# Perceiver front end: grouped return of distances, alternating products, statistics by quarters, weight transfers on one queue

**Profile.** One profiled execution on the slowest core, in us unless ns is written; L12 is line 12 of the kernel. 1 busy time (PEld: TensorE's weight loads), 2 busy tenths in 40 slices (PEclk: granted clock), 3 DMA queues, 4 the chain that ended last, 5 costly groups with the idle time before them and its releaser, 6 DMA issues.

```text
span 872.3 us, 15942 instructions
## 1 busy us (share of the span) xinstructions
PE 733.6 (84%) x5566; PEld 566.5 (65%) x5566; DVE 659.8 (76%) x1419; ACT 412.3 (47%) x814; POOL 441.9 (51%) x377
## 2 busy tenths in 40 slices
PE   4994736630968999999999999989889999999998
PEld 2773212110646786678877788778668878878987
DVE  5663949789778789998789989798998797444342
ACT  2663636430135554355454556743446445554533
POOL 6000000000126676779868898677678968443443
PEclk9998979775979999999999999999999999999999
DMA  6566927541611410211111111111022121000000
GB/s 192 181 182 145 282 61 211 181 157 59 197 34 37 134 37 25 62 38 37 38 37 38 37 50 38 26 36 38 25 86 85 39 85 50 1 25 1 25 25 25
DMA packets 79121, 66.76 MB, mean 77 GB/s; under 512 B 22955, under 2 KB 66502, under 8 KB 79046
## 3 DMA queue, kind: packets, MB, share of 16 engines
q1 hardware_dynamic: 59382, 50.15, 20.0%
q10 hardware_dynamic: 19664, 15.63, 5.6%
HBM read 51.42 MB, written 13.11 MB: 74 GB/s over the span
## 4 chain that ended last, share of the span: by engine, by line
PE 46%; DVE 18%; issue 6%; POOL 2%; ACT 2%; DVEq 0%; POOLq 0%; ACTq 0%
PE bank L1189 9%; PE bank L978 7%; PE bank L979 6%; PE bank L980 6%; DVE d_acc L1782 3%; PE bank L1177 3%; PE bank L1121 3%; PE bank L1133 2%; DVE d_xc L1799 2%; DVE d_y L1819 2%; PE bank L1250 1%; PE bank L1251 1%; PE bank L1252 1%; DVE d_zs L1792 1%; PE bank L999 1%
## 5 line engine op out<-in xcount | busy, mean ns | idle before, releaser
L1782 DVE SCALAR_TENSOR_TENSOR d_acc<-bank,cw,d_acc 128x504 f32<-128x504 f32 (+2 forms) x192 | 140.7, 733 | 41.0 <-ACT d_acc L1394 35.7
L1554 POOL TENSOR_TENSOR d_steps<-d_da_s,tri 128x1024 fp32r<-128x1024 f32 x64 | 125.1, 1955 | 22.8 <-DVE d_da_s L1744 22.8
L1189 PE MATMUL bank<-w_out,d_yg 128*128 128x256 f32 x512 | 128.3, 394 | 0.0
L1575 POOL TENSOR_TENSOR d_yg<-d_y,d_zs 128x512 f32<-128x512 f32 x64 | 84.0, 1313 | 83.7 <-DVE d_y L1819 83.6
L1541 POOL MEMSET d_gate<- 128x4 f32 x1 | 0.1, 110 | 209.1 <-POOLq L311 209.1
L1566 POOL TENSOR_TENSOR d_M<-d_decay,d_G 128x512 f32<-128x512 f32 x64 | 87.8, 1372 | 34.2 <-PE bank L1177 16.5
L1189 PEld LDWEIGHTS bank<-w_out,d_yg 128*128 128x128 f32 x512 | 92.6, 191 | 14.4
L1595 POOL TENSOR_TENSOR d_steps<-d_th,d_steps 128x256 fp32r<-128x256 f32 x72 | 52.9, 757 | 72.2 <-ACT d_steps L1490 70.2
L1394 ACT ACTIVATE d_acc<-bank,cb,cw 128x512 f32<-128x512 f32 x64 | 49.7, 777 | 82.0 <-PE bank L980 81.9
L792 PE MATMUL bank<-cr,ident 128*128 128x512 f32 (+1 forms) x52 | 34.5, 751 | 54.5 <-ACT w_in L671 36.9
L1585 POOL TENSOR_TENSOR d_accq<-d_accq,d_ysq 128x512 f32<-128x512 f32 x60 | 79.2, 1320 | 0.1
(11 more groups left out here) (285 smaller groups left out, 1877.2 us busy)
## 6 DMA issues: line engine op xcount, KB each, us to landing
cr<-in_ctx_dram SPq DMA_DIRECT2D x32, 512.0 KB, 4.8
d_w_tile<-w_low SPq DMA_DIRECT2D x64, 256.0 KB, 2.7
cr<-in_L_attn_W_in_dram ACTq DMA_DIRECT2D x16, 256.0 KB, 4.1
w_low<-a_ct ACTq DMA_DIRECT2D x16, 256.0 KB, 4.8
w_in<-e_pair SPq DMA_DIRECT2D x16, 256.0 KB, 3.7
e_pair<-cr ACTq DMA_DIRECT2D x9, 256.0 KB, 2.4
e_pair<-a_ct ACTq DMA_DIRECT2D x9, 256.0 KB, 2.8
X<-in_x_dram SPq DMA_DIRECT2D x4, 512.0 KB, 6.5
```

The costliest lines, as they stand in the source:

```text
L1189: mm = pe.matmul((p_o0, p_o1)[t // 2][:, half(t)], lhsT=yg[:, i % 2, P * t:P * t + P], rhs=w_out[:, c, :], start=(c == 0 and t % 2 == 0), ...
L1554: pool.tensor_tensor(steps[:, i % 2], da_s[:, g % 2, :, 2 * c:2 * c + 2].rearrange("p q (h o) -> p q h o", o=1).broadcast_to([P, 2 * GT, 2 ...
L1575: pool.tensor_tensor(yg[:, i % 2], y1[:, i % 2], zs[:, i % RING], ALU.mult).then_inc(sm["yg_done"], 1)
L1782: ins = v.scalar_tensor_tensor(a, p_x[:, :].rearrange(AL, t=T)[:, :, 0:T - back], cw[:, i % CT, k:k + 1], a, ALU.mult, ALU.add)
```

**Starting point.**

| what | value |
|---|---|
| median of 3 runs | 874.84 us |
| profiled execution, its time | 874.06 us |
| its span in the profile | 872.3 us |
| PE busy | 733.6 us, 84% |
| DVE busy | 659.8 us, 76% |
| ACT busy | 412.3 us, 47% |
| POOL busy | 441.9 us, 51% |
| mean granted TensorE clock | 0.939 of full speed |

**Task.**

```python
def _align_one(small, large):
    D = _pairwise_euclidean(small, large)      # sqrt(max(aa + bb - 2 a @ b.T, 0))
    R = _dtw_cost(D)                           # R[i,j] = D[i,j] + min(up, left, diag)
    i_idx, j_idx, valid = _backtrack(R, T_small, T_large)
    contrib = small[i_idx] * valid[:, None]
    return jnp.zeros((T_large, d)).at[j_idx].add(contrib)
...
x = _layernorm(x)      # the rows that the distances are taken of
...
conv(xBC, conv_w) + conv_b; y * D_param; norm_w * rmsnorm(y) @ W_out; W1, b1, W2, b2, Ws1, bs1, Ws2, bs2
```

**Change tried.** The last two tiles of distances are copied from one SBUF tile to the other, without DRAM, a row of a batch and a block at a time (16 transfers, four of them from ScalarE's queue); the first 14 come back in three groups of 5, 5 and 4 tiles. The first slots wait by block instead of by quarter of the rows. The two batches of a tile alternate in the products. The statistics of the tokens are made by quarters, and the first loads are ordered to match. SyncE issues all loads and stores of the weight pieces, three pieces before each pair of look-up copies. Small weights are loaded as rows and turned by TensorE, and ScalarE scales `w_out` and copies `later` and `sel` in place of VectorE.

```diff
+            skip = tb("skip", [CT, 2])
...
+            rows = sqd[0:CT + 1, :, :].rearrange("c q (u p) -> c (q u) p", p=P)
...
+            def copy_rows(engine, n, blocks):
+
+                for g in blocks:
+                    for b in range(PAIR):
+                        row = 32 * QUAD[g] + n * PAIR + b
+                        engine.dma_start(Dk[row:row + 1, CHUNK * g:CHUNK * g + T, :],
+                                         ds[T * b:T * b + T, n % 2, BI * g:BI * g + BI]).then_inc(dist_in[g], 16)
...
+            groups = ((0, 5), (5, 10), (10, NT - 2))
+            straight = NT - groups[-1][1]
...
+                        n = 0
+                        n += ld(rows[0:CT + 1, 0:TAPS, :].rearrange("c k p -> c (k p)"),
+                                conv_w.rearrange("(c p) o k -> c (p o k)", p=P))
+                        n += ld(rows[0:CT + 1, TAPS, :], conv_b.rearrange("(c p) -> c p", p=P))
+                        n += ld(rows[0:CT, TAPS + 1, :], norm_w.rearrange("(c p) -> c p", p=P))
+                        n += ld(rows[0:E, TAPS + 2, :], b1)
+                        n += ld(rows[E:E + 1, TAPS + 2, :], bs1.rearrange("(o h) -> o h", o=1))
+                        n += ld(skip[:, :], D_param.rearrange("(c h) -> c h", h=2))
                         for r in range(0, G3, E + 1):
                             n += ld(b_raw[r:r + E, :], b2)
                             n += ld(b_raw[r + E:r + E + 1, :], bs2.rearrange("(o d) -> o d", o=1))
+                        yield
...
+                        yield
+                        for part in range(W_PARTS):
+                            q = slice(CT // W_PARTS * part, CT // W_PARTS * (part + 1))
+                            n += ld(w_out[:, q, :], W_out.rearrange("(c p) n -> p c n", p=P)[:, q, :])
+                            yield
+                        assert n == N_W
+
+                    def store(n):
+
+                        sp.wait_ge(a_root, n + 1)
+                        sp.dma_start(dist_rows[n * P:n * P + P, :], ds[:, n % 2, :]).then_inc(dist_out[n % 2], 16)
+
+                    def reload(first, end):
...
+                        for par in range(2):
+                            sp.wait_ge(dist_out[par], 16 * len(range(par, end, 2)))
                         for g in range(BLOCKS):
-                            first = CHUNK * g + quarter * q
-                            sp.dma_start(Dk[32 * QUAD[g]:32 * QUAD[g] + 32, first:first + quarter, :],
-                                         dist[:, quarter * q:quarter * q + quarter, BI * g:BI * g + BI]
-                                         ).then_inc(dist_in[q], 16)
-                    assert weights() == N_W
+                            sp.dma_start(Dk[32 * QUAD[g] + PAIR * first:32 * QUAD[g] + PAIR * end, CHUNK * g:CHUNK * g + T, :],
+                                         dist[PAIR * first:PAIR * end, :, BI * g:BI * g + BI]).then_inc(dist_in[g], 16)
+
+
+                    tokens(0)
+                    load(0)
+                    load(1)
+                    tokens(1)
+                    load(2)
+                    tokens(2)
+                    load(3)
+                    tokens(3)
+                    for n in range(NT):
+                        if n + CR < NT:
+                            load(n + CR)
+                        if n < NT - straight:
+                            store(n)
+                        else:
+                            sp.wait_ge(a_root, n + 1)
+                            copy_rows(sp, n, range(BLOCKS) if n < NT - 1 else range(2))
+                        for first, end in groups:
+                            if n == end + (0 if end == NT - straight else 1):
+                                reload(first, end)
...
-                    with sp.Fori(0, CHUNKS // 2) as c:
-                        look_ups(c * 2, 2)
-                    assert CHUNKS % 2 == 1
+                    def load_piece(i):
+                        dst, sem_ = piece_views(i)[0], raw_in[i % RAW]
+                        src = W_in.rearrange("(c p) n -> p c n", p=P)
+                        if i >= RAW:
+                            sp.wait_ge(w_diff, i - RAW + 1)
+                        if i < IN_PIECES:
+                            c, o = piece_columns(i)
+                            sp.dma_start(dst, src[:, c, o:o + PIECE]).then_inc(sem_, 16)
+                        elif i == IN_PIECES:
+                            sp.dma_start(dst.rearrange("p (c n) -> p c n", c=KC), src[:, :, 2 * INNER:PROJ]).then_inc(sem_, 16)
...
+                    def store_piece(i):
+                        _, upper, lower = piece_views(i)
+                        sp.wait_ge(w_lower, i + 1)
+                        if i < IN_PIECES:
+
+                            c, o = piece_columns(i)
+                            which, first = o // INNER, o % INNER // P
+                            sp.dma_start(w_low[first:first + PIECE // P, :, which, c, :].rearrange("u p n -> p u n"),
+                                         lower.rearrange("p (u n) -> p u n", n=P)).then_inc(low_out[i % 4], 16)
+                        elif i > IN_PIECES:
+                            e = i - IN_PIECES - 1
+                            sp.dma_start(e_pair[e, :, :, 0, :].rearrange("a p d -> p a d"),
+                                         upper.bitcast(F32).rearrange("p (a d) -> p a d", a=2)).then_inc(up_out[i % 2], 16)
+                            sp.dma_start(e_pair[e, :, :, 1, :].rearrange("a p d -> p a d"), lower.rearrange("p (a d) -> p a d", a=2)).then_inc(low_out[i % 4], 16)
...
+                    def pieces():
+                        for i in range(PIECES):
+                            store_piece(i)
+                            if i + RAW < PIECES:
+                                load_piece(i + RAW)
+                            yield
+
+                    sp.wait_ge(a_mm, NT)
+                    for i in range(RAW):
+                        load_piece(i)
+                    sp.wait_ge(s_const, 1)
+                    work, small = pieces(), weights()
+                    for c in range(0, CHUNKS - 1, 2):
+                        for _ in range(3):
+                            next(work, None)
+                        next(small, None)
+                        look_ups(c, 2)
                     look_ups(CHUNKS - 1, 1)
-                    sp.wait_ge(s_w, 16 * N_W)
-
...
-                    for t in range(NT):
-                        if t % (NT // 4) == 0:
-                            v.wait_ge(s_x[t // (NT // 4)], 16)
-                        v.bn_stats(bn_a[:, t, :], X[:, t, :]).then_inc(dve_done, 1)
-                        ch.n += 1
-                    v.wait_ge(dve_done, ch.n)
-                    for t in range(NT - 1):
-                        v.bn_aggr(mv_a[:, t, :], bn_a[:, t, :])
-                    v.bn_aggr(mv_a[:, NT - 1, :], bn_a[:, NT - 1, :]).then_inc(a_norm, 1)
-                    v.wait_ge(a_sd, 1)
-                    ch.link(v.reciprocal(rs_a[:, :], sd_a[:, :]))
+                    def statistics(q):
+                        tiles = range(NT // 4 * q, NT // 4 * q + NT // 4)
+                        v.wait_ge(s_x[q], 16)
+                        for t in tiles:
+                            ins = v.bn_stats(bn_a[:, t, :], X[:, t, :])
+                        ch.link(ins)
+                        for t in tiles:
+                            ins = v.bn_aggr(mv_a[:, t, :], bn_a[:, t, :])
+                        ins.then_inc(a_norm, 1)
+
+                    def scales(q):
+                        v.wait_ge(a_sd, q + 1)
+                        t = slice(NT // 4 * q, NT // 4 * q + NT // 4)
+                        ch.link(v.reciprocal(rs_a[:, t], sd_a[:, t]))
...
+                        early = isinstance(n, int) and 0 < n < 4
+                        if early:
+                            statistics(n)
...
+                        if early:
+                            scales(n)
...
+                    statistics(0)
+                    scales(0)
                     normalise(0, 0)
                     ahead(v, fetch, clamp)
...
-                        if s % (T // 4) == 0 and s < T:
-                            v.wait_ge(dist_in[s // (T // 4)], 16 * BLOCKS)
+                        if s % CHUNK == 0 and s < CHUNK * BLOCKS:
+                            v.wait_ge(dist_in[s // CHUNK], 16 * (len(groups) + straight * PAIR))
...
-                    for w in (cw[:, :, :], cb[:, :], cw_bc[:, :], cb_bc[:, :]):
-                        v.tensor_scalar(w, w, 0.5, None, ALU.mult)
-                    for c in range(CT):
-                        v.tensor_scalar(w_out[:, c, :], w_out[:, c, :], nw[:, c:c + 1], None, ALU.mult)
-                    v.tensor_copy(later[:, :], later_f[:, :])
-                    v.tensor_copy(sel[:, :, :], sel_f[:, :, :])
...
+                    def deviations(q):
+                        act.wait_ge(a_norm, q + 1)
+                        t = slice(NT // 4 * q, NT // 4 * q + NT // 4)
```

(120 more changed lines are left out.)

**After the run.** New time over old: 1.011, so slower.

The changed kernel takes 884.11 us (median of 14 runs, 879.29 to 888.93), the kernel before 874.67 us (14 runs). The ratio is 1.011, 95% interval 1.0091 to 1.0129: slower by 1.1%. The profiled execution took 882.63 us, its span is 880.9 us.

What follows compares the result with a forecast made beforehand. The front end was taken as one serial path (products bound by TensorE, return of the distances, slots, look-ups), whose savings move everything behind it. Gains of 9 + 5 + 1 + 12 = 27 us take 874.8 to 848 us, range 838 to 860.

Steps and rivals of the forecast that it cites:

- the return: Distances coming back before the first slot: a saved DRAM trip against fourteen or more queued issues, taken as 1 us gained.
- 9 us by alternating: Products on TensorE: alternating the two batches lets all overlap, about 0.6 us a tile, 9 us over 15 tiles.
- 5 us by quarters: Token statistics by quarters: first tile starts near 8 instead of 14.18 us, partly taken back by later quarters; 5 us gained.
- Slots, 12 us: Slots: the 12.07 us wait for ScalarE, held issuing transfers, goes; smaller waits go, a few new ones come; 12 us gained.
- After the slots, 0 us: Between slots and look-ups: VectorE loses 4.28 us of work, but eight last copies take 6 us; start hardly earlier, 0 us.
- The strongest way to end slower, 881 us: SyncE's some 130 issues starve ScalarE: slots keep 101 us, look-ups 6 us later, copies 5 us, products gain nothing; slower 0.02.
- the sum of 27 us: Whole front end: gains of 9 + 5 + 1 + 12 us, taking 874.8 to 848 us.

**Why the prediction was wrong.**

**Main cause.** The kernel became slower because of the new way in which the distances come back, above all because they come back in transfers that write only 8 to 10 partitions each. With the old way of returning them put back, and all else of the change kept, the kernel took 852.62 us instead of 884.11 us. In the profiles, 11.6 us of these 31.5 us are a later end of VectorE's last clamp, which closes the products, and 17.8 us a longer wait before the first slot of the recurrence. With that old return (all 16 tiles through DRAM, then 16 transfers), cutting its transfers into 8 partitions by 64 rows instead of 32 partitions by 16 rows lowered the rate from 216 to 82 GB/s, raised their time in the queue from 11.18 to 27.83 us and the kernel's time to 875.40 us. Four transfers of 32 partitions by 64 rows kept 191 GB/s and 856.09 us, and with the slow cut's source spread over DRAM the wait before the first slot fell only from 32.05 to 29.17 us. So neither the number of transfers nor the order in a partition nor the place in DRAM is the reason.

By the Trainium skill (SBUF — State Buffer, section Door 1: The DMA port swizzle) a transfer's rate depends on how many of 16 ports its partitions reach, all 16 together giving about 436 GB/s; an estimate from that page is 218 GB/s for 32 neighbouring partitions on 8 ports, 82 for 12 on 3, and 54 for 8 on 2. The traces agree in direction, with 216 GB/s for 32, 74 for 12 (48 to 57 in long stretches) and 48 for 8 in the changed kernel; but the old return cut into 16 transfers to 8 partitions reached 82, above the estimate for one of them. The same skill (DMA: Bandwidth & Descriptors, section Why a DMA increments its semaphore by 16 and not by 1) says that a transfer whose outermost size is 8 on both sides is given to 8 of the 16 engines; by the same rule one of 12 gets 12. An estimate by this rule of the Trainium skill alone, from the 216 GB/s, is 162 GB/s for 12 and 108 for 8. The 74 and 82 GB/s are below that, so fewer engines would not explain the rates by themselves. Each piece also took longer: 24.5 ns of an engine's time in the return to 32 partitions, 38 ns in the same return cut to 8, and 57.5 ns to 12 (worked out from the share of the 16 engines' time, 114.2%, 67.8% and 104.1%, the 7460, 7426 and 2518 packets, and windows of 10, 26 and 8.7 us). No run changes the ports and keeps the engines, so what makes a piece slower stays open.

**The step that failed: the return, taken as a gain of 1 us; it cost 31.5 us.** The prediction set a saved trip through DRAM against fourteen or more issues at up to 0.75 us each behind the last products. These are 10.5 us, more than the whole wait of 8.86 us that was to shrink, so the gain did not follow from its own numbers; measured were 15.4 us of issuing. It put down nothing for the two groups of five tiles that come back while the products run, and did not ask what rate a transfer to 8 or 10 partitions has. The wait became 28.18 us instead of 8.86 us. It also missed what a slow transfer does to those behind it: after the first group TensorE waited 8.5 us for a context tile and ScalarE 8.48 us for a store, after the second the last two roots waited 6.05 us. So the last clamp ended at 68.97 us, where the old return has it at 57.42 us. Of the 31.5 us, the groups alone cost 18.8 us (without the copies from tile to tile, 871.40 us against 852.62 us) and the copies alone 9.0 us (with one group at the end, 861.57 us). In that last kernel the copies were issued for 5.03 us ahead of the returning group and 4.33 us behind it, together about what they cost. Whether early groups of 32 partitions would have stalled the products too was not run.

**Products, 9 us by alternating and 5 us by quarters: right, and larger.** Eight products take 1.08 us, the time that four took, and a tile 2.69 instead of 3.61 us, 0.92 us where 0.6 was forecast; the norm products of the two batches overlapped as well, eight in 0.61 us. Without the stalls of the return the last clamp ends 74.69 - 57.42 = 17.3 us earlier, where 14 were forecast (no run separates the two parts); in the changed kernel itself 5.7 us of this were left.

**Slots, 12 us: right, slightly too large.** The 12.07 us during which ScalarE was held while issuing is gone, and the slots take 91.18 instead of 101.27 us, 10.1 us less. ScalarE now waits longer for stored weight pieces, and VectorE's longest wait for ScalarE is 4.2 us. Waits of ScalarE and VectorE after, 100 to 190 us and 100 to 201 us, in all, times, longest:

```profile
ACT cr L738 <- DMA e_pair<-cr: 17.3, 7, 4.3
```

```profile
DVE a_xt L679 <- DMA table<-Dk: 9.7, 1, 9.7
DVE Nk L630 <- ACT Wk L770: 6.7, 3, 4.2
```

ScalarE waited 17.3 us in all for those stores, where it had been 10.3 us. Two of them left about 1 us late, behind look-up copies in the queue (pieces ready at 159.59 and 174.72 us, stores issued at 160.73 and 175.67 us); five others left within 0.05 us, so this is only a part of the 7 us, and the rest stays open.

**After the slots, 0 us: wrong by 4.6 us.** The prediction let the look-ups start no earlier and no later. VectorE was rid of the scaling of `w_out`, but then waited 9.7 us for the look-up table. The queue's last rows after the change show why:

```profile
186.54 2.52 SPq L470 DMA_DIRECT2D table<-Dk  x4
189.10 0.59 SPq L501 DMA_DIRECT2D e_pair<-cr  x1
189.73 0.47 SPq L503 DMA_DIRECT2D e_pair<-a_ct  x1
192.22 0.36 SPq L501 DMA_DIRECT2D e_pair<-cr  x1
192.62 0.47 SPq L503 DMA_DIRECT2D e_pair<-a_ct  x1
193.13 5.59 SPq L470 DMA_DIRECT2D table<-Dk  x8
```

The last eight copies stand behind the store of the last piece at 192.62 us, which ScalarE finished at 192.19 us, and the slots ended at 188.34 us. The prediction had named this queue, but not that the copies wait in it for ScalarE's last piece. The kernel with the old return has the same wait, 8.46 us, so it is not what made the change slower than before.

**The strongest way to end slower, 881 us,** came within 3.1 us of the measured 884.11 us, but in the main by another path, and that is luck: it let ScalarE starve, the slots keep 101 us and the products gain nothing, while the slots took 91.18 us and the products were quicker. Two of its terms went the right way: it had the look-ups 6 us later and the copies at 5 us, and measured were 4.6 us more between slots and look-ups and 9.0 us for the copies alone. These two terms on top of 874.8 us make 886 us; 881 us needs the 5 us by quarters kept, which it does not say.

Without its mispriced return the sum of 27 us would have been near, in part because misses offset each other (products 3.3 us larger, slots smaller, the start of the look-ups later): the kernel with the old return is 874.02 - 852.62 = 21.4 us quicker than the kernel before in the same session.

**What to carry to other kernels.**

Before a transfer is split so that it can start earlier, look at how many partitions each part still writes: a quarter of the partitions per part cost about two and a half times the time for the same bytes here (27.83 us in the queue instead of 11.18 us), and loads and stores queued behind a slow transfer came late (a wait of 8.5 us for one context tile). When work moves to one queue, list its last rows and ask which of them the next stage waits for; a copy that saved a trip through memory saved nothing here, where its issue stood ahead of the bulk (9.0 us slower).

**What the runs showed of the hardware.**

Transfers of 256-byte pieces from DRAM moved 216 GB/s when each wrote 32 partitions, 82 GB/s when the same pieces were cut into transfers of 8 partitions, and the middle of one group to 8 partitions, with four copies queued behind it, 48 GB/s. The issues took longer as well: 16 transfers of 32 partitions stood 11.18 us in the queue, the same bytes in 16 transfers of 8 partitions 27.83 us. Four transfers of 10 partitions took 5.62 us, and a single context load behind those 2.09 us instead of 0.37 us. With 8 partitions the DMA engines were also less busy, 67.8% of the 16 engines' time instead of 114.2% (above 100% because the times of pieces overlap).

Products for the two halves of TensorE's columns overlapped fully when they alternated: eight took 1.08 us, as four did when one half came after the other.
